# Repeating v by DMA inside SBUF, and summing over head rows in four column tiles of TensorE

## The edit

The projections `Wv`, `Wg` and `Wo` and the group-norm vectors are put into another order of features: value feature d of the 16 heads of a chunk now lies on 16 neighbouring partitions, and feature d in block d % 4. `Wv` and `Wg` are loaded in this order, `Wo` and the vectors are reordered once by GpSimd. `vT` takes the same row layout as a scan buffer (4 x 65 columns). The products with `rep` are gone: SyncE issues, for every round, four DMAs from `vT` to the scan buffer, each repeating 16 rows eight times (128 rows of 1040 bytes). There are four scan buffers instead of two. VectorE multiplies the scan buffer by k in place. In `y_col` each of the four sums of a round writes its own 32 rows of the bank, so that the four are column tiles of TensorE. `headsum` and `mean8` are built for the new order.

```diff
-            for k in range(RD // DD):
-                take("vrep", int(part), k, bank=VRING[k % len(VRING)])
+            pass
...
-        head8 = sb("head8", [P, P])
         mean8 = sb("mean8", [P, P])
-        rep = sb("rep", [P, S0, P])
-        pick = sb("pick", [P, S0, P])
-        rowsel = sb("rowsel", [P, S0])
+        headsum = sb("headsum", [P, P])
+        pick = sb("pick", [P, S0 // RD, 2 * P // S0])
+        same_head = sb("same_head", [P, P // S0])
...
-        kT, vT, rT, gT = (sb(n, [P, C, T]) for n in ("kT", "vT", "rT", "gT"))
+        kT, rT, gT = (sb(n, [P, C, T]) for n in ("kT", "rT", "gT"))
+        vT = sb("vT", [P, C, NB, SEG])
         decay = sb("decay", [P, C, DD, NB, SEG])
-        scan = [sb(f"scan{k}", [P, RD, NB, SEG]) for k in range(2)]
+        scan = [sb(f"scan{k}", [P, RD, NB, SEG]) for k in range(len(ROUNDS))]
...
+        def place_of(d):
+
+            return d % RD * (2 * P // S0) + d // RD * (P // S0)
...
+            if w in ("Wv", "Wg"):
+                by_place = A(0, w).rearrange("(c h d) n -> d h c n", c=C, d=S0)
+                for d in range(S0):
+                    at = place_of(d)
+                    load(natural[w][at:at + P // S0], by_place[d])
+            else:
+                load(natural_wo if w == "Wo" else natural[w], A(0, w).rearrange(chunks, p=P))
...
+            def spread_v(j, first=False):
+
+                sp.wait_ge(*taken(j, "v"))
+                for r, (c, d0) in enumerate(ROUNDS):
+                    if not first and r < len(ROUNDS) - 1:
+                        sp.wait_ge(sig["p_used"], nth(j - 1, "p_used", r + 1))
+                    elif not first:
+                        sp.wait_ge(*full(j - 1, "att"))
+                    for d in range(RD):
+                        at = place_of(d0 + d)
+                        rows_of_d = vT[at:at + P // S0, c].rearrange("h b t -> h (b t)")
+                        sp.dma_start(scan[r][:, d].rearrange("p b t -> p (b t)"),
+                                     rows_of_d[:, None, :].to_broadcast([P // S0, S0, NB * SEG]))\
+                            .then_inc(v_spread[r], 16)
...
+            for a8 in range(S0):
+                own_rows = ident[:, a8 * P // S0:(a8 + 1) * P // S0]
+                if a8 == 0:
+                    step(pool.tensor_copy(same_head[:], own_rows))
+                else:
+                    step(pool.tensor_tensor(same_head[:], same_head[:], own_rows, ALU.add))
+            step(pool.tensor_scalar(mean8[:].rearrange("p (a h) -> p a h", h=P // S0),
+                                    same_head[:, None, :].to_broadcast([P, S0, P // S0]), 1.0 / S0, None, ALU.mult))
...
+            for e in range(S0 // RD):
+                step(pool.tensor_copy(pick[:, e, e * P // S0:(e + 1) * P // S0], headsum[:, 0:P // S0]))
+            step(pool.memset(vT[:], 0.0))
...
+            by_place = "p (h a b) -> p b a h"
+            for c in range(C):
+                step(pool.tensor_copy(natural["Wo"][:, :, c * P:(c + 1) * P].rearrange("p k (b a h) -> p k b a h", a=S0 // RD, b=RD),
+                                      natural_wo[:, :, c * P:(c + 1) * P].rearrange("p k (h a b) -> p k b a h", a=S0 // RD, b=RD)))
+            step(pool.tensor_copy(placed_gn[:].rearrange("p (b a h) -> p b a h", a=S0 // RD, b=RD),
+                                  staged_gn[:].rearrange(by_place, a=S0 // RD, b=RD)))
...
-                    v = scan[r % 2][:, k * DD:(k + 1) * DD, :, 0:L]
+                    v = scan[r][:, k * DD:(k + 1) * DD, :, 0:L]
...
-                    whole(j, ("v",), vT[:])
+                    whole(j, ("v",), vT[:, :, :, 1:], src=bank("v")[:].rearrange("p (c b t) -> p c b t", c=C, b=NB))
...
-                    act.wait_ge(*full(j, "x5", "g"))
-                if r >= 2:
-                    act.wait_ge(sig["p_used"], nth(j, "p_used", r - 1))
-                act.activation(scan[r % 2][:, :, :, 0], s0[:, c, :, d0:d0 + RD].rearrange("p b d -> p d b"), ACT.Copy)\
+                act.wait_ge(v_spread[r], (j + 1) * 16 * RD)
+                act.activation(scan[r][:, :, :, 0], s0[:, c, :, d0:d0 + RD].rearrange("p b d -> p d b"), ACT.Copy)\
                    .then_inc(sig["state_row"], 1)
...
-                by_head(j, "bon", head8, ruk)
-
-            def y_rep(j, r):
-
-                c, d0 = ROUNDS[r]
-                pe.wait_ge(*taken(j, "v"))
-                for k in range(SCANS):
-                    pe.wait_ge(*spare(j, "vrep", r, k))
-                    for e in range(DD):
-                        ins = pe.matmul(bank("vrep", r, k)[:, e * T:(e + 1) * T], rep[:, d0 + k * DD + e], vT[:, c],
-                                        start=True, stop=True)
-                    ins.then_inc(fills("vrep", r, k), 1)
+                by_head(j, "bon", headsum, ruk)
 
             def y_col(j, r):
 
                 c, d0 = ROUNDS[r]
                 if r == 0:
                     pe.wait_ge(*spare(j, "att"))
+                pe.wait_ge(sig["p"], nth(j, "p", (r + 1) * SCANS))
                 for d in range(RD):
-                    if d % DD == 0:
-                        pe.wait_ge(sig["p"], nth(j, "p", r * SCANS + d // DD + 1))
-                    ins = pe.matmul(bank("att")[:, chunk_cols(c)], pick[:, d0 + d], scan[r % 2][:, d, :, 0:L],
-                                    start=d0 + d == 0, stop=d0 + d == S0 - 1)
+                    rows_of_d = slice(d * P // RD, (d + 1) * P // RD)
+                    ins = pe.matmul(bank("att")[rows_of_d, chunk_cols(c)], pick[:, d0 // RD], scan[r][:, d, :, 0:L],
+                                    start=d0 == 0, stop=d0 == S0 - RD)
...
-                dve.tensor_tensor(bonv[:], by_chunk(bank("bon")[:]), vT[:], ALU.mult).then_inc(drains("bon"), 1)
+                dve.tensor_tensor(seqs(bonv), bank("bon")[:].rearrange("p (c b t) -> p c b t", c=C, b=NB), vT[:, :, :, 1:],
+                                  ALU.mult).then_inc(drains("bon"), 1)
...
-                    dve.wait_ge(*full(j, "vrep", r, k))
-                    dve.tensor_tensor(scan[r % 2][:, k * DD:(k + 1) * DD, :, 1:],
-                                      bank("vrep", r, k)[:].rearrange("p (d b t) -> p d b t", d=DD, b=NB),
-                                      by_seq(kT[:, c])[:, None].to_broadcast([P, DD, NB, L]), ALU.mult)\
-                       .then_inc(drains("vrep", r, k), 1)
+                    kv = scan[r][:, k * DD:(k + 1) * DD, :, 1:]
+                    dve.tensor_tensor(kv, kv, by_seq(kT[:, c])[:, None].to_broadcast([P, DD, NB, L]), ALU.mult)\
+                       .then_inc(sig["expanded"], 1)
                 for k in range(SCANS):
-                    dve.wait_ge(*taken(j, "vrep", r, k))
-                    line = scan[r % 2][:, k * DD:(k + 1) * DD].rearrange("p d b t -> p (d b t)")
+                    dve.wait_ge(sig["expanded"], nth(j, "expanded", r * SCANS + k + 1))
+                    line = scan[r][:, k * DD:(k + 1) * DD].rearrange("p d b t -> p (d b t)")
                     dve.tensor_tensor_scan(line, decay[:, c].rearrange("p d b t -> p (d b t)"), line, 0.0, ALU.mult, ALU.add)\
                        .then_inc(sig["scanned"], 1)
```

More of the change, by code:

```diff
@@ L67 @@
 NORMS = {"x": 4, "y": 2}
-CONSTS_BUILT = 62
+CONSTS_BUILT = 44
 FIXED = {"y_bonus": VRING[0], "x_half1": SRING[0], "x_half2": SRING[0], "x_half3": SRING[0]}
@@ L176 @@
     "gate_tanh": 1, "state_row": len(ROUNDS), "scanned": len(ROUNDS) * SCANS, "p": len(ROUNDS) * SCANS,
-    "p_used": len(ROUNDS) - 1, "ruk": C, "square": 1, "rstd_att": 1, "affine_att": 1, "gated": 1, "ffn_mix": 2 * C,
+    "p_used": len(ROUNDS) - 1, "expanded": len(ROUNDS) * SCANS, "ruk": C, "square": 1, "rstd_att": 1, "affine_att": 1, "gated": 1, "ffn_mix": 2 * C,
     "x2": 1, "kk_squared": 1, "resid": 5, "mask_rows": 1,
@@ L227, in build @@
         colnames = ["L0_xattn_ln1_w", "L0_xattn_ln1_b", "L0_xattn_ln2_w", "L0_xattn_ln2_b", "L0_xattn_maa_x",
-                    "L0_xattn_time_decay", "L0_xattn_faaaa", "L0_xattn_gn_w", "L0_xattn_gn_b", "L0_xattn_ffn_maa_k",
+                    "L0_xattn_time_decay", "L0_xattn_faaaa", "L0_xattn_ffn_maa_k",
                     "L0_xattn_ffn_maa_r", "L2_xattn_ln1_w", "L2_xattn_ln1_b", "L2_xattn_q_b", "L2_xattn_k_b",
@@ L236, in build @@
             VROWS += size
-        VCOLS = VROWS + 2 * C
+        VCOLS = VROWS + 4 * C
         staged = sb("staged", [VROWS, P])
         staged_kv = sb("staged_kv", [C, 2 * P])
+        staged_gn, placed_gn = (sb(n, [2 * C, P]) for n in ("staged_gn", "placed_gn"))
         vec = sb("vec", [P, VCOLS])
@@ L248, in build @@
         bq1, bk1 = vec_of("bq1")[0:64], vec_of("bk1")[0:64]
-        kv3_b = vec[:, VROWS:VCOLS].rearrange("p (k c) -> p c k", k=2)
+        kv3_b = vec[:, VROWS:VROWS + 2 * C].rearrange("p (k c) -> p c k", k=2)
+        for k, n in enumerate(("L0_xattn_gn_w", "L0_xattn_gn_b")):
+            cols[n] = vec[:, VROWS + (2 + k) * C:VROWS + (3 + k) * C]
         bq1s = sb("bq1s", [64, GROUPS])
@@ L290, in build @@
         bonv = sx
```

(32 more changed lines are left out.)

## The computation

```python
r, k, v = xr @ Wr.T, xk @ Wk.T, xv @ Wv.T         # g from Wg, decay from a small two-layer product
# per head, state S[8, 8], over the 64 tokens t (i: key feature, d: value feature)
S[i, d] = decay[t, i] * S[i, d] + k[t, i] * v[t, d]
att[t, d] = sum_i r[t, i] * S_before[i, d]  + (sum_i r[t, i] * faaaa[i] * k[t, i]) * v[t, d]
a4 = att.reshape(b, l, H, S)                      # mean and variance over the 8 features of a head
att = ((a4 - m) * rsqrt(var + EPS)).reshape(b, l, E) * gn_w + gn_b
x = x + att * g @ Wo.T
# then layer norm, token shift, and a gated two-matrix feed-forward part
```

## Baseline

| what | value |
|---|---|
| measured time, median of 3 | 2929.32 us (2925.02 to 2936.57) |
| span of the profiled execution | 2914.5 us |
| TensorE busy | 2488.5 us (85%) |
| TensorE weight loads | 1693.7 us (58%) |
| VectorE busy | 1676.6 us (58%) |
| ScalarE busy | 1097.5 us (38%) |
| GpSimd busy | 819.7 us (28%) |
| chain that ended last | PE 58%, DVE 28%, issue 10%, ACT 3%, POOL 1% |
| mean granted TensorE clock | 0.944 of full |
| DMA | 35.33 MB, mean 12 GB/s |

### Its profile

The page is one execution under the profiler, slowest core; times in us unless marked ns, Lnnn a source line. Parts: engine busy times, 40 slices in busy tenths (PEclk is TensorE's granted clock), DMA queues, the critical chain, the costliest instruction groups (busy, mean ns, idle before and its releaser), DMA issues.

```text
span 2914.5 us, 45793 instructions
## 1 busy us (share of the span) xinstructions
PE 2488.5 (85%) x15363; PEld 1693.7 (58%) x15363; DVE 1676.6 (58%) x3555; ACT 1097.5 (38%) x2171; POOL 819.7 (28%) x658
## 2 busy tenths in 40 slices
PE   4688888979888898898888989798888988988868
PEld 3466565755556565565665656556565655656645
DVE  2565764657556465564656646566564755656543
ACT  1234343343433334334343333434433343343333
POOL 4232331323213232232322313233132322313222
PEclk8899999999999899999999999999998999999999
DMA  5000000000000000000000000000000000000000
GB/s 159 14 3 5 15 5 16 2 11 9 4 16 5 11 7 4 16 5 13 5 5 16 5 16 1 12 8 5 16 5 11 7 4 16 5 14 3 4 1 4
DMA packets 82420, 35.33 MB, mean 12 GB/s; under 512 B 61668, under 2 KB 81416, under 8 KB 82184
## 3 DMA queue, kind: packets, MB, share of 16 engines
q1 hardware_dynamic: 80564, 30.85, 4.2%
q10 hardware_dynamic: 1620, 1.27, 0.2%
HBM read 27.91 MB, written 4.19 MB: 11 GB/s over the span
## 4 chain that ended last, share of the span: by engine, by line
PE 58%; DVE 28%; issue 10%; ACT 3%; POOL 1%; DVEq 0%; ACTq 0%; POOLq 0%
PE bank L952 20%; PE bank L1290 8%; PE bank L1211 5%; PE bank L1173 5%; PE bank L1100 4%; DVE newton L1413 4%; DVE rstd L1418 3%; DVE newton L1415 3%; PE bank L1005 3%; DVE scan L1503 3%; PE bank L945 2%; PE bank L1207 2%; DVE stats L1392 2%; DVE mx L1566 2%; PE bank L1179 2%
## 5 line engine op out<-in xcount | busy, mean ns | idle before, releaser
L666 POOL TENSOR_TENSOR arena<-arena,head 128x512 f32<-128x512 f32 (+1 forms) x224 | 317.5, 1444 | 779.4 <-ACT arena L732 352.5
L819 ACT ACTIVATE probs<-probs 128x512 f32<-128x512 f32 x320 | 201.6, 630 | 349.1 <-DVE probs L1570 349.0
L1566 DVE TENSOR_REDUCE mx<-bank 128x8 f32<-128x512 f32 (+1 forms) x320 | 219.9, 687 | 140.2 <-PE bank L1173 87.8
L1100 PEld LDWEIGHTS bank<-ident,probs 128*128 128x128 f32 x1280 | 146.9, 143 | 205.6 <-issue 122.7
L732 ACT ACTIVATE probsT<-bank 128x512 f32<-128x512 f32 x320 | 189.7, 593 | 199.4 <-PE bank L1100 197.5
L1557 DVE TENSOR_TENSOR b_tok<-bank,b_tok 128x512 f32<-128x512 f32 x64 | 44.3, 692 | 330.4 <-PE bank L1290 244.9
L1570 DVE TENSOR_TENSOR probs<-bank,mx 128x512 f32<-128x512 f32 x320 | 221.2, 691 | 19.1
L641 POOL TENSOR_TENSOR scan<-scan,rT 128x512 f32<-128x512 f32 x128 | 204.6, 1622 | 95.6 <-DVE scan L1503 95.6
L1100 PE MATMUL bank<-ident,probs 128*128 128x128 f32 x1280 | 206.6, 285 | 24.0 <-DVE o_tok L1585 24.0
L1211 PE MATMUL bank<-arena,qT 128*64 128x512 f32 x768 | 225.1, 667 | 0.0
L1503 DVE TENSOR_TENSOR_SCAN scan<-decay,scan 128x520 f32<-128x520 f32 x128 | 174.4, 1403 | 0.0
(11 more groups left out here) (228 smaller groups left out, 4979.8 us busy)
## 6 DMA issues: line engine op xcount, KB each, us to landing
Kaug<-in_mask_Bx1xSxS_ff SPq DMA_DIRECT2D x64, 128.0 KB, 2.7
x_tok<-in_x SPq DMA_DIRECT2D x16, 256.0 KB, 2.7
ctx_tok<-in_ctx SPq DMA_DIRECT2D x16, 256.0 KB, 2.8
out<-b_tok SPq DMA_DIRECT2D x16, 256.0 KB, 2.2
m_w<-in_L_xattn_mlp_w SPq DMA_DIRECT2D x2, 1024.0 KB
fc_w<-in_L_xattn_fc_w SPq DMA_DIRECT2D x1, 1024.0 KB
proj_w<-in_L_xattn_proj_w SPq DMA_DIRECT2D x1, 1024.0 KB
crow<-in_ctx SPq DMA_DIRECT2D x32, 4.0 KB
```

The costliest lines, as they stand in the source:

```text
L666: pool.tensor_tensor(dst, src[:, None, :].to_broadcast([P, CH, n_keys]), head16[:, :, None].to_broadcast([P, CH, n_keys]), ALU.mult)\
L819: act.activation(slot, slot, ACT.Exp).then_inc(sig[f"exp{layer}"], 1)
L1100: ins = pe.transpose(bank("T", layer, n)[:, m * P:(m + 1) * P], probs[n % 3][:, m * P:(m + 1) * P], ident[:])
L1566: dve.tensor_reduce(top, scores, AX, ALU.max).then_inc(sig["vector_step_x"], own_x.one())
```

## Measured

Slower: a run takes 2.3% more time than it did.

The changed kernel takes 2987.06 us (2980.88 to 3004.58) against 2927.17 us before (the three runs above and a fourth), a ratio of 1.0229 with a 95% interval of 1.0183 to 1.0275. It is slower by 60 us, where 2887 us had been forecast. Some executions of one kernel fall in a slower state at a lower granted clock, and ratios compare runs of the faster state alone, so a ratio can differ from that of two medians.

The account below looks back on a forecast made before the run. VectorE's chain was taken as the bound, so only what it waits for counts: 3.0 + 1.0 - 1.2 = 2.8 us a tile, 45 us in 16 tiles; 2929 - 45 + 3 gives 2887 us, between 2835 and 2935.

Parts of the forecast that it names:

- the sum: Whole kernel: 3.0 + 1.0 - 1.2 = 2.8 us a tile won, 45 us in 16 tiles, against 3 us of setup.
- Both TensorE and VectorE have hardly a pause in the stretch, and the end is set mostly through VectorE.: Between query, value and receptance products and next layer norm: TensorE busy 23.29, VectorE 22.62 of 25 us; chain mostly VectorE.
- The eight repeat products of the first round lie on the chain, 3.01 us, and go.: First round: VectorE's chain passes through these TensorE products; removing them counts as 3.01 us won a tile.
- the 4.0 us expected: Gain a tile: 3.0 us from first-round repeats plus 1.0 us of VectorE's 2.4 us idle in the 25 us.
- Sixteen transfers of 133 KB a tile are hidden.: Repeats by DMA: each lands in about 2.7 us, v is ready some 10 us before use, so no wait.
- Startup: Setup before the tiles: loading and reordering weights by feature place costs about 3 us once.
- The multiply with two SBUF operands costs 0.15 us more each, 1.2 us a tile.: VectorE's eight 686 ns multiplies a tile: both operands from SBUF beside GpSimd, 0.15 us longer each, 1.2 us a tile.
- The column tiles save about 5 us a tile.: TensorE's head sums, 7.7 us a tile: four column tiles side by side, perhaps 5 us less a tile.
- The strongest way to the other side: late transfers hold up ScalarE, 2960 us.: First transfers late: ScalarE delays layer 2's query and VectorE, 4 us a tile; slower by over 0.5% had chance 0.13.
- the multiplies would stretch by half: VectorE's multiplies, in the slower case beside late transfers: they take half as long again, together about 2960 us.

## Looking back

### Why the prediction was wrong

The forecast was 2887 us, 1.4% faster; the kernel takes 2987 us, 2.3% more than the kernel before by the ratio. The main cause is TensorE's clock. Relieved of its products while VectorE multiplies and scans, TensorE pauses there for 3.5 us at a time where it had paused for 1.6 at most, and is granted its half clock for longer (643 us in the run against 326), so that unchanged products behind it run slower. With the sums over head rows made full-width again, which gives TensorE 79 us more to do and leaves VectorE's multiplies as slow, the kernel took 2931 instead of 2987 us, at a mean clock of 0.936 instead of 0.892.

The second cause is the multiply by k. It now reads two SBUF operands and is stretched beside GpSimd (686 to 1027 ns in the mean), which makes VectorE's chain longer and TensorE's longest pause there with it (3.5 us, and 2.3 in most tiles with k in PSUM). With the k operand in PSUM, against the same extra product on TensorE read by nobody, the kernel took 2908 instead of 2953 us, and the half clock lasted 486 instead of 584 us. Four waits for TensorE grew by 3.7 us a tile, VectorE's own stretch by 2.1, and 1.9 was won: 3.9 us a tile, 58 us in 15 tiles, of the 60 measured.

Each of the two repairs alone took away the whole loss, so the 60 us can't be divided between the causes. Nor does the clock tell all: with k in PSUM TensorE was still at half clock for 13.0 us of a tile in the stretch where it was 16.8 after the change and none before, and the kernel was as fast as the one before (2908 us, a ratio of 1.002).

The step that failed is the sum: it had no term for the clock. The profile before held the hint. In these 5 us steps (busy time of PE, PEld, DVE, ACT and POOL, then clock, DMA share and GB/s) the clock was 0.66 behind a pause of TensorE and 1.00 in the full stretch behind that:

```profile
1410.00:1415.00 5.00, 2.12 (x20) 1.15 (x16) 4.72 (x10) 1.55 (x4) 3.51 (x4) 1.00 0.00 0
1415.00:1420.00 5.00, 4.86 (x17) 4.18 (x18) 1.53 (x4) 1.14 (x3) 1.26 (x1) 0.66 0.00 0
1420.00:1425.00 5.00, 5.00 (x23) 2.58 (x21) 4.61 (x7) 1.44 (x3) 0.92 (x1) 1.00 0.00 0
```

Point by point:

- *Both TensorE and VectorE have hardly a pause in the stretch, and the end is set mostly through VectorE.* Right. The conclusion drawn from it was half right: that TensorE's time there is worth little was seen, that an idle TensorE can be worth less than nothing was not. This is the step that failed. The Trainium skill (TensorE: Matmul & The Clock Gate, HAM oscillation — how this bites in real kernels) says that waits for transfers between groups of products put TensorE back on its lower clock, and advises to arrange the work so that it stays warm. Here the waits are for results of VectorE, ScalarE and GpSimd, and the trace shows the same effect: 1.00 in the stretch before, 0.50 in the middle of it after.
- *The eight repeat products of the first round lie on the chain, 3.01 us, and go.* They went, but they had also been the ones to run while the clock was low. Now the q product runs in their place: 649 ns a record instead of 414, 1.6 us a tile, with 1.5 us more wait for g. Of the 4.0 us expected 1.9 was won, and this wait took most of that back.
- *Sixteen transfers of 133 KB a tile are hidden.* Right. They land 3.9 us after their issue, not 2.7, but in the tile looked at the sixteen were issued in 13.1 us from 1427.2 on, and ScalarE wrote the first column of round 0 at 1438.6. ScalarE waited for a transfer four times in the whole run, 15.3 us, all within the first 120 us. Startup didn't grow either: the first reciprocal of the group norm came at 94 us before and at 93 us after.
- *The multiply with two SBUF operands costs 0.15 us more each, 1.2 us a tile.* The mechanism was right, the size was not: 341 ns each, 2.7 us a tile, less 0.5 us by which the scans are shorter. The stretch comes by whether GpSimd works at that moment: the 64 multiplies that met no GpSimd instruction took 0.68 to 0.69 us, the 64 that met one 0.99 to 1.67 us. The Trainium skill (SBUF — State Buffer, SBUF: two separate sides) has VectorE's instructions with two SBUF inputs and GpSimd's share a pair of ports, of which one holds all while it works. By that rule a PSUM operand frees the multiply, and the runs agree: 682 ns, with 689 ns the longest of 128, half of them beside GpSimd.
- *The column tiles save about 5 us a tile.* They save 4.6 us of TensorE's busy time (122.4 to 48.8 us in 16 tiles), and with the slow multiplies the kernel is 56 us slower for it, by the clock. The repeats by DMA without them took 2931 us, a ratio of 1.0018 (0.9981 to 1.0055) to the kernel before.
- *The strongest way to the other side: late transfers hold up ScalarE, 2960 us.* The wrong one. Transfers were in time; the slower side came from the clock, which was no rival at all. That the multiplies would stretch by half, which stood beside it, did come about.

What stays open: the two losses don't add. With k in PSUM the wide sums brought nothing (2918 against 2908 us), and the half clock shows up at another place of the tile: in the 5 us that begin 20 us behind the reciprocal it held 14% of the time with the wide sums alone and 100% with both edits (means of 13 tiles). Why it does was not tried. Nor was a kernel tried that keeps the repeats on TensorE and takes the column tiles alone.

### What to carry to other kernels

Work taken off TensorE in a stretch in which another engine sets the pace can gain nothing, and it can cost: look in the trace for what TensorE will do with the time, and which products come next, as they pay for a clock that has fallen. Before moving an operand of VectorE from PSUM to SBUF, look at what GpSimd does at that moment; the other operand can be the one that goes to PSUM, as k did here for 45 us by the medians and 40 by the ratios. And judge two repairs by running both, since here each cured the whole loss alone and together they did no better.

### What the runs showed of the hardware

- Useless work on TensorE can speed a kernel up: 79 us more of products with zeros gave 56 us back; one unread k product a tile, eight matmul records of 0.4 to 0.6 us, gave 34 us by the medians and 22 by the ratios (1.0229 to 1.0155, whose intervals overlap a little).
- TensorE's granted clock fell to half where the engine paused for 3.5 us after the change, and with k in PSUM also in tiles whose longest pause in that stretch was 2.3 us. In the 35 us from 145 us behind the reciprocal on it was at half for 16.8 and 13.0 us of a tile in these two, and for 3.9 us with the full-width sums.
- A two-operand fp32 multiply of 128x512 on VectorE took 678 to 1671 ns with both operands in SBUF and 654 to 693 ns with one in PSUM, with GpSimd multiplying beside half of them in either case.
- Four column tiles of 128x32 took 48.8 us for what full-width products did in 122.4 us, a factor of 2.5 and not of four; each record lasts as long or longer (483 ns against 386), part of it at half clock.
- SBUF to SBUF transfers of 128 rows of 1040 bytes, sixteen a tile, kept DMA busy for 66% of the 19 us around them; the first round's multiplies on VectorE, in the same 19 us, took 0.68 to 0.69 us as before.
